# Moving weight splits, a scale computation and the query copy to other places of a software-pipelined gated layer

## The chip, the cores and the metric

The kernel runs on one core of one Trainium2 chip. The metric is the device time of one execution in microseconds; the figure for the kernel before is the median of three executions. A trace of one further execution was taken with the hardware profiler.

## The reference

One layer on `x` of shape (2, 2048, 512), with 128 context rows per batch:

```python
# cross attention, 16 heads of 32; masks (1 = keep) of batch and of query row
q = layernorm(x) @ Wq.T + bq;  k = ctx @ Wk.T + bk;  v = ctx @ Wv.T + bv
att = where(mask, q k^T / sqrt(32), -1e9)
x = x + tanh(g_xattn) * softmax(att) v
# gated experts: a shared one for all tokens, and the best 2 of 8 for each token
h = layernorm(x)
shared = (silu(h @ shared_gate) * (h @ shared_up)) @ shared_down
p = softmax(h @ router);  coef = p of the best two, else 0
routed = sum_e coef_e * (silu(h @ gate_e) * (h @ up_e)) @ down_e
x = x + tanh(g_ffn) * (routed + shared)
```

## The kernel before, in words

The 4096 tokens are 32 tiles of 128. A first pass takes each tile through layer norm, queries, attention, second norm, router and the shared expert, and lists the rows of each expert. A second pass runs the experts on 71 gathered tiles, a third adds up. The change touches the first pass alone.

**Split products.** f16 products with nearly f32 accuracy are made of halves: a weight matrix is scaled by a power of two (from its largest absolute value), cast to f16 by ACT (the high half), and DVE makes the low half as scaled weight minus high half. Each product is then three f16 matmuls.

**The pipeline of the first pass.** Each engine runs a program of its own, and semaphores order them. Iteration `it` works on several tiles, each at another stage: tile `it` (layer-norm statistics), `it-1` (normalised, L700), `it-2` (queries), `it-3` (scores and exponents), `it-4` (probabilities times values), `it-5` and `it-6` (attention output, second norm), `it-7` and later (router, ranks, shared expert). Iterations 0 to 23 ("the head") are written out, 24 to 31 are a counted loop with two iterations in its body, and the rest is written out again.

**Order on TensorE (PE) in one iteration.** `turn_probs(0)` (L1450), `scores(0)` (L1534), `shared_up` (L1508 to L1510, from iteration 8), `mix_values(0)` (L1558), `turn_probs(1)` and the transposes of the normalised tile (L1450), `shared_rest(0)` (gate products in odd iterations, down products, L1518 to L1520, in even ones), `mix_values(1)`, `turn_probs(2)`, `scores(2)`, `shared_rest(1)`, transposes for the second norm, `mix_values(2)`, `turn_probs(3)`, the queries (48 f16 matmuls, L1573 to L1575), `mix_values(3)`, then rank (L1647) and router products (L1458 to L1460). A head's scores go to PSUM; DVE adds the mask and takes the maximum (`maxima(k)`, L982), GpSimd (POOL) subtracts it (`shift(k)`, L586), ACT takes the exponent (`exponent(k)`, L685; the last four heads by L740), PE transposes the result and ACT copies it out (`take_probs(k)`, L678) as the weights of `mix_values(k)`. `normalise` (L994, L996) empties the bank that `mix_values` fills.

**Order on ACT in one iteration.** `take_probs(0)`, the normalised tile (L700), `take_probs(1)`, high half of the tile (L706), `exponent(0)`, router exponent (L712), in the loop the cast of one expert chunk (`split_high`, L801) and in the head `midway(it)`, `exponent(1)`, `take_probs(2)`, L727, `take_probs(3)`, in odd iterations L733, `exponent(2)`, the last exponents (L740), and q with its bias from PSUM to SBUF (L747). The next iteration's `scores(0)` needs L747, its `mix_values(0)` needs `take_probs(0)`.

**Order on DVE in one iteration.** `normalise(1)`, second norm, `maxima(0)`, ranks, attention residual, `maxima(1)`, low half of the tile (L1037), `normalise(0)`, in the head `midway(it)`, `maxima(2)`, `bn_stats` (L1046), in the loop the low half of an expert chunk (`split_low`, L1185), `maxima(3)`, small router steps, low half of the second-norm tile (L1087, which the router products need), first-norm statistics, shared-expert steps (L1097, L1103, L1111). `beside(it)` of an engine runs behind iteration `it`, in the head only.

**Scales.** Largest values of weight chunks are collected per partition in `peak`. `turn_peaks(k)` transposes it on PE, `top_peaks(k)` takes the maxima on DVE and puts them on a diagonal, `spread_peaks(k)` spreads them to all partitions by a matmul, `all_peaks(k)` copies them out, `scale_of` makes a scale of one. Set 2 is for the shared expert, set 3 for the experts.

Of the kernel before, what the change touches and what calls it, by code (L numbers as in the profile page):

```python
# [48 lines left out]
def build(nc, x, ctx_t, pad, sub, gates, wq_t, wk_t, wv_t, bq, bk, bv, router, w_gu, w_down, s_gu, s_down, out):  # L49
# [11 lines left out]
    with ExitStack() as ctx:  # L61
# [299 lines left out]
        SPREAD_AT = 256  # L361
        PEAK_BANK = {1: G_BANK, 2: U_BANK, 3: P_BANK}
# [11 lines left out]
        EXPERT_IT = 19  # L374
        SHARED_HI, SDOWN_HI, SMALL_HI, EXPERT_HI, DOWN_HI = 1, 3, 4, 5, 5 + EXPERT_CHUNKS
# [284 lines left out]
        def _(act):  # L660
# [11 lines left out]
            def body(J, v):  # L672
# [13 lines left out]

                n, j, u = tile(J, v, LD)
# [9 lines left out]
                if live(n, NT):  # L697
                    act.wait_ge(ln1_norm, n + 1)
                    need(act, xt_done, n - 1)
                    a.activation(xn[u], x_in[u], ACT.Identity, scale=norm[u][:, 1:2], bias=norm[u][:, 2:3]).then_inc(xn_ready, 1)  # L700
                take_probs(1)
# [11 lines left out]
                if isinstance(J, int):  # L713
                    midway(SPAN1 * J + v)
                else:
                    split_high(SPAN1 * J + v - HEAD1)
# [13 lines left out]
                if live(n, NT) and u == 1:  # L730
                    act.wait_ge(fu_done, j + 1)
                    need(act, f_h_lo_done, j)
                    a.activation(s_t, bank[G_BANK][:, :], ACT.Tanh, scale=half_back[:, :]).then_inc(f_act_ready, 1)  # L733
                exponent(2)
# [7 lines left out]
                n, j, u = tile(J, v, LQ)  # L742
                if live(n, NT):
                    act.wait_ge(q_done, n + 1)
                    need(act, s_done, group(n - 2, EC - 1))
                    for c in range(EC):
                        last = a.activation(q_t[u][:, c * P:(c + 1) * P], bank[0][:, c * P:(c + 1) * P], ACT.Identity,  # L747
                                            scale=w_back[:, 0:1], bias=bq_s[:, c:c + 1])
                    last.then_inc(q_ready, 1)
# [4 lines left out]
            def beside(it):  # L754
# [15 lines left out]
                if it == SHARED_IT + 2:  # L770
                    act.wait_ge(scale_set, 3)
                    a.activation(shared_halves(0)[0], slot(0), ACT.Copy, scale=w_scale[:, 5:6]).then_inc(prep_hi, 1)
# [11 lines left out]
            def midway(it):  # L784
                if it == SHARED_IT + 3:
                    a.activation(shared_halves(1)[0], slot(1), ACT.Copy, scale=w_scale[:, 5:6]).then_inc(prep_hi, 1)
                if it == SHARED_IT + 4:
                    act.wait_ge(scale_set, 4)
                    a.activation(swd[:, 0, :], sd_raw, ACT.Copy, scale=w_scale[:, 3:4]).then_inc(prep_hi, 1)
                if it == SHARED_IT + 5:  # L790
# [112 lines left out]
        def _(dve):  # L903
# [11 lines left out]
            def top_peaks(k):  # L915

                dve.wait_ge(peak_moved, 2 * k - 1)
                d.tensor_reduce(peak_top[:, :], bank[PEAK_BANK[k]][:, 0:P], AX.X, ALU.max).then_inc(scale_step, 1)
# [4 lines left out]
            def all_peaks(k):  # L923

                dve.wait_ge(peak_moved, 2 * k)
                d.tensor_copy(peak_all[:, :], bank[PEAK_BANK[k]][:, SPREAD_AT:SPREAD_AT + SPREAD_COLS]).then_inc(peak_read, 1)
# [31 lines left out]
            def keys_and_values():  # L958
# [5 lines left out]
                last.then_inc(kv_set, 1)  # L964
                dve.wait_ge(kv_mm, 2)
# [9 lines left out]
            def body(J, v):  # L975
# [65 lines left out]
                if isinstance(J, int):  # L1041
                    midway(SPAN1 * J + v)
                maxima(2)
# [3 lines left out]
                if not isinstance(J, int):  # L1047
                    split_low(SPAN1 * J + v - HEAD1)
# [39 lines left out]
                if isinstance(J, int) and SPAN1 * J + v == EXPERT_IT + 1:  # L1088
                    top_peaks(3)
                if isinstance(J, int) and SPAN1 * J + v == EXPERT_IT + 2:  # L1090
                    all_peaks(3)
                if live(n0, NT):
# [42 lines left out]
            def beside(it):  # L1135
# [5 lines left out]
                if it == 2:  # L1141
                    keys_and_values()
                if it == SHARED_IT + 1:
                    top_peaks(2)
                if it == SHARED_IT + 2:
                    all_peaks(2)
                    scale_of(5, 21, SMALL)
                    scale_of(3, 3, SMALL)
# [5 lines left out]
                if it == EXPERT_IT + 2:  # L1154
                    scale_of(1, 16, SMALL)
# [683 lines left out]
```

## Time and profile before

| | |
|---|---|
| median of three executions | 1083.66 us (1083.02 to 1087.26) |
| profiled execution, its own time | 1087.47 us |
| span of its instructions | 1085.7 us |
| mean granted TensorE clock | 0.968 of full |
| PE, DVE, ACT, POOL busy | 1008.5, 770.6, 501.9, 421.2 us |

The profiled execution lies above the median, at the upper end of the runs. A granted clock of 1.00 is 2.4 GHz; in a stretch in which part ran at 1.2 GHz the mean lies between 0.5 and 1. Busy time of PE counts modelled ends of pipelined matmuls.

### The profile page before, as it was taken

The page shows a single profiled execution, that of the slowest core. Times are in us where ns is not written, and L with a number is a line of the kernel's source. Part 1 is how long each engine was busy: PE and PEld are TensorE (multiplying, and loading weights), DVE is VectorE, ACT ScalarE, POOL GpSimd, SP SyncE. Part 2 cuts the span into 40 slices and gives each one's busy share as a digit, 9 for nine tenths or more (in the row PEclk, how much of TensorE's full clock was granted, in tenths as well). Part 3 has the DMA queues.
Part 4 walks back from the last instruction along what each step waited for, and adds up shares of the span by engine and source line. Part 5 has one row for each costly group of instructions (what it writes and reads, how often), then busy time and mean ns, then how long its engine had stood idle before and what let it go on. Part 6 is the DMA issues. An engine that isn't in the chain of part 4 may idle for free.

```text
span 1085.7 us, 30597 instructions
## 1 busy us (share of the span) xinstructions
PE 1008.5 (93%) x10160; PEld 768.7 (71%) x10161; DVE 770.6 (71%) x2796; ACT 501.9 (46%) x1011; POOL 421.2 (39%) x604
## 2 busy tenths in 40 slices
PE   5999999999999999999987999999999999889893
PEld 4788899999998888888875455555555555666672
DVE  4567899989977888887777766666666666255355
ACT  2356666556655666665543444444444443111110
POOL 4343465555555454554434222222222220353442
PEclk9787999999999999999999999999999999989997
DMA  9532356232332222332163333333333351476776
GB/s 371 214 108 91 102 174 248 70 101 92 111 112 100 64 92 80 110 110 99 51 217 83 109 110 112 115 116 115 116 116 116 116 155 59 143 265 212 272 243 232
DMA packets 78507, 149.81 MB, mean 138 GB/s; under 512 B 19856, under 2 KB 25104, under 8 KB 75600
## 3 DMA queue, kind: packets, MB, share of 16 engines
q1 hardware_dynamic: 46512, 67.58, 19.3%
q0 software_dynamic: 12848, 35.93, 11.2%
q10 hardware_dynamic: 19056, 45.10, 10.8%
q8 instruction: 56, 0.92, 0.3%
q14 instruction: 35, 0.29, 0.1%
HBM read 93.51 MB, written 55.05 MB: 137 GB/s over the span
## 4 chain that ended last, share of the span: by engine, by line
PE 77%; issue 7%; DVE 7%; ACT 3%; POOL 3%; DMA 1%; another core or an unknown queue 0%; SPq 0%; DVEq 0%; POOLq 0%; ACTq 0%
PE bank L1450 10%; PE bank L1458 8%; PE bank L1460 8%; PE bank L1459 8%; PE bank L1558 8%; PE bank L1534 5%; PE bank L1508 5%; PE bank L1510 5%; PE bank L1509 4%; PE bank L1575 2%; PE bank L1573 2%; PE bank L1574 2%; PE bank L1518 2%; PE bank L1519 2%; PE bank L1520 2%
## 5 line engine op out<-in xcount | busy, mean ns | idle before, releaser
L1509 PE MATMUL bank<-arena,weights 128*128 128x128 f16 x1024 | 179.7, 221 | 6.8 <-issue 6.8
L1510 PE MATMUL bank<-arena,weights 128*128 128x128 f16 x1024 | 179.7, 221 | 5.7 <-issue 5.3
L1508 PE MATMUL bank<-arena,weights 128*128 128x128 f16 x1024 | 180.1, 221 | 4.9 <-issue 4.2
L1450 PE MATMUL bank<-ident,arena 128*128 128x128 f32 (+1 forms) x1336 | 178.9, 270 | 2.6 <-DVE arena L1359 1.7
L629 POOL DMA_INDIRECT arena<-normed_rows,arena x71 | 68.6, 966 | 247.8 <-PE bank L1450 234.7
L1450 PEld LDWEIGHTS bank<-ident,arena 128*128 128x128 f32 (+1 forms) x1336 | 143.5, 141 | 23.5 <-issue 3.6
L586 POOL TENSOR_TENSOR arena<-arena 128x512 f32<-128x512 f32 x96 | 101.0, 1052 | 121.8 <-DVE arena L982 121.0
L1558 PE MATMUL bank<-arena 128*128 128x33 f32 x1024 | 136.0, 278 | 11.0 <-ACT arena L678 10.8
L1558 PEld LDWEIGHTS bank<-arena 128*128 128x128 f32 x1024 | 129.9, 198 | 18.2 <-ACT arena L678 15.8
L982 DVE CUSTOM_DVE_ANT_0 arena<-bank,arena 128x128 f32<-128x128 f32 x512 | 116.9, 284 | 27.5 <-PE bank L1534 25.8
L678 ACT ACTIVATE arena<-bank 128x512 f32<-128x512 f32 x128 | 75.8, 592 | 106.2 <-PE bank L1450 104.0
L1508 PEld LDWEIGHTS bank<-arena,weights 128*128 128x128 f16 x1024 | 100.9, 98 | 13.6 <-issue 7.3
L1458 PE MATMUL bank<-weights,arena 128*128 x284 | 107.7, 379 | 2.0 <-issue 1.5
L1509 PEld LDWEIGHTS bank<-arena,weights 128*128 128x128 f16 x1024 | 100.9, 99 | 11.1 <-issue 8.9
L1459 PE MATMUL bank<-weights,arena 128*128 x284 | 107.6, 379 | 0.0
L1460 PE MATMUL bank<-weights,arena 128*128 x284 | 107.6, 379 | 0.0
L1510 PEld LDWEIGHTS bank<-arena,weights 128*128 128x128 f16 x1024 | 100.9, 99 | 8.8 <-issue 8.7
L1370 DVE TENSOR_SCALAR arena<-bank,arena,w_back 128x512 f32<-128x512 f32 x71 | 57.5, 810 | 54.7 <-PE bank L1460 54.7
L1573 PE MATMUL bank<-arena 128*128 128x128 f16 x512 | 94.7, 228 | 1.4 <-DVE arena L1037 1.4
L1574 PE MATMUL bank<-arena 128*128 128x128 f16 x512 | 94.6, 228 | 0.0
L1575 PE MATMUL bank<-arena 128*128 128x128 f16 x512 | 94.4, 228 | 0.0
L640 POOL DMA_INDIRECT weights<-expert_rows,arena x60 | 57.9, 965 | 69.0 <-DVE weights L1420 51.9
(239 smaller groups left out, 2278.4 us busy)
## 6 DMA issues: line engine op xcount, KB each, us to landing
expert_rows<-arena ACTq DMA_DIRECT2D x71, 256.0 KB, 2.1
arena<-in_x SPq DMA_DIRECT2D x64, 256.0 KB, 3.0
x_rows<-arena SPq DMA_DIRECT2D x49, 256.0 KB, 2.1
arena<-x_rows SPq DMA_DIRECT2D x45, 256.0 KB
weights<-in_w_gu ACTq DMA_DIRECT2D x8, 1024.0 KB, 8.1
normed_rows<-arena SPq DMA_DIRECT2D x32, 256.0 KB
out<-weights ACTq DMA_DIRECT2D x32, 256.0 KB, 2.1
weights<-in_w_down ACTq DMA_DIRECT2D x4, 1024.0 KB, 14.5
```

The lines of the kernel that those rows point to most:

```text
L982: last = d.tensor_tensor_reduce(score[u][:, hh * T:(hh + 1) * T], bank[2 + k % 2][:, h * T:(h + 1) * T], mask_bias[u], 1.0, LOWEST, ALU.ad ...
L1450: last = t.transpose(dst[:, c * P:(c + 1) * P], src[:, c * P:(c + 1) * P], (ident16 if src.dtype == F16 else ident)[:, :])
L1458: t.matmul(dst, hi[:, rows], w_hi(c), start=(c == 0), stop=False)
L1459: t.matmul(dst, hi[:, rows], w_lo(c), start=False, stop=False)
L1460: last = t.matmul(dst, lo[:, rows], w_hi(c), start=False, stop=(c == chunks - 1))
L1508: t.matmul(at, shared(c, part, 0, dc), x_hi_c, start=(c == 0), stop=False)
L1509: t.matmul(at, shared(c, part, 0, dc), x_lo_c, start=False, stop=False)
L1510: last = t.matmul(at, shared(c, part, 1, dc), x_hi_c, start=False, stop=(c == EC - 1))
L1558: last = t.matmul(bank[A_BANK][:, at:at + D + 1], probs_t[k % 2][:, h * P:(h + 1) * P], vaug[:, u, k * HG + h, :], start=True, stop=True)
L1573: t.matmul(dst, wq[:, 0, at:at + P], x_hi[:, xs], start=(ci == 0), stop=False)
L1574: t.matmul(dst, wq[:, 0, at:at + P], x_lo[:, xs], start=False, stop=False)
L1575: last = t.matmul(dst, wq[:, 1, at:at + P], x_hi[:, xs], start=False, stop=(ci == EC - 1))
```

## The change

Five things are moved, and none is taken out.

1. In the loop, ACT's cast of an expert chunk moves from behind the router exponent to ahead of `take_probs(1)`, behind L700; DVE's low half moves from behind `bn_stats` to ahead of `maxima(2)`. In the head, ACT's `midway` moves with it.
2. The casts of the shared expert's weights on ACT come later by a step: the first leaves `beside(5)` for `midway(6)`, the second stays in an iteration of its own as `midway(7)`, the next two go to 8 and 9. Part of DVE's scale steps go from `beside(5)` to `beside(6)`.
3. The experts' scale (set 3) is made an iteration earlier: `whole_peaks` in iteration 19, transpose, diagonal, spread and read-back in iteration 20. It no longer uses the bank of `turn_probs` but the upper half of the bank of the up products, which is empty between `shared_up(0)` in an even iteration and `shared_up(1)` in the next; PE waits there for the read-back. PE's waits in `beside(20)` and `beside(21)` go.
4. In iterations up to 8, q (L747) goes ahead of `exponent(2)` and the last exponents on ACT.
5. The bias steps of keys and values on DVE are taken apart: keys in `beside(2)`, values in `beside(3)`.

```diff
@@ build
-        SPREAD_AT = 256
-        PEAK_BANK = {1: G_BANK, 2: U_BANK, 3: P_BANK}
+        SPREAD_AT = P
+        PEAK_BANK, PEAK_AT = {1: G_BANK, 2: U_BANK, 3: U_BANK}, {1: 0, 2: 0, 3: 2 * P}
@@ scalar: body
+                def queries_back():
+                    n, j, u = tile(J, v, LQ)
+                    if live(n, NT):
+                        act.wait_ge(q_done, n + 1)
+                        need(act, s_done, group(n - 2, EC - 1))
+                        for c in range(EC):
+                            last = a.activation(q_t[u][:, c * P:(c + 1) * P], bank[0][:, c * P:(c + 1) * P], ACT.Identity,
+                                                scale=w_back[:, 0:1], bias=bq_s[:, c:c + 1])
+                        last.then_inc(q_ready, 1)
...
                     a.activation(xn[u], x_in[u], ACT.Identity, scale=norm[u][:, 1:2], bias=norm[u][:, 2:3]).then_inc(xn_ready, 1)
+                if isinstance(J, int):
+                    midway(SPAN1 * J + v)
+                else:
+                    split_high(SPAN1 * J + v - HEAD1)
                 take_probs(1)
...
                     a.activation(r_exp, bank[1][:, 0:NX], ACT.Exp, scale=w_back[:, 4:5], bias=logit_neg, accum_out=r_sum).then_inc(r_exp_done, 1)
-                if isinstance(J, int):
-                    midway(SPAN1 * J + v)
-                else:
-                    split_high(SPAN1 * J + v - HEAD1)
                 exponent(1)
...
+                early = isinstance(J, int) and SPAN1 * J + v <= SHARED_IT + 5
+                if early:
+                    queries_back()
                 exponent(2)
...
-                n, j, u = tile(J, v, LQ)
-                if live(n, NT):
-                    act.wait_ge(q_done, n + 1)
...
+                if not early:
+                    queries_back()
@@ scalar: beside
-                if it == SHARED_IT + 2:
-                    act.wait_ge(scale_set, 3)
-                    a.activation(shared_halves(0)[0], slot(0), ACT.Copy, scale=w_scale[:, 5:6]).then_inc(prep_hi, 1)
@@ scalar: midway
                 if it == SHARED_IT + 3:
+                    act.wait_ge(scale_set, 3)
+                    a.activation(shared_halves(0)[0], slot(0), ACT.Copy, scale=w_scale[:, 5:6]).then_inc(prep_hi, 1)
+                if it == SHARED_IT + 4:
                     a.activation(shared_halves(1)[0], slot(1), ACT.Copy, scale=w_scale[:, 5:6]).then_inc(prep_hi, 1)
-                if it == SHARED_IT + 4:
+                if it == SHARED_IT + 5:
                     act.wait_ge(scale_set, 4)
                     a.activation(swd[:, 0, :], sd_raw, ACT.Copy, scale=w_scale[:, 3:4]).then_inc(prep_hi, 1)
-                if it == SHARED_IT + 5:
+                if it == SHARED_IT + 6:
                     act.wait_ge(prep_hi, SDOWN_HI + 1)
@@ vector: body
                 if isinstance(J, int):
                     midway(SPAN1 * J + v)
+                else:
+                    split_low(SPAN1 * J + v - HEAD1)
                 maxima(2)
...
                     d.bn_stats(stats2[u5], x1[u5]).then_inc(ln2_stats, 1)
-                if not isinstance(J, int):
-                    split_low(SPAN1 * J + v - HEAD1)
                 maxima(EC - 1)
...
                 if isinstance(J, int) and SPAN1 * J + v == EXPERT_IT + 1:
-                    top_peaks(3)
-                if isinstance(J, int) and SPAN1 * J + v == EXPERT_IT + 2:
                     all_peaks(3)
+                    scale_of(1, 16, SMALL)
@@ vector: beside
                 if it == 2:
-                    keys_and_values()
+                    key_rows()
+                if it == 3:
+                    value_rows()
...
                 if it == SHARED_IT + 2:
                     all_peaks(2)
                     scale_of(5, 21, SMALL)
+                if it == SHARED_IT + 3:
                     scale_of(3, 3, SMALL)
...
-                if it == EXPERT_IT + 2:
-                    scale_of(1, 16, SMALL)
+                if it == EXPERT_IT + 1:
                     scale_of(2, 17)
@@ vector: midway
+                if it == EXPERT_IT:
+                    whole_peaks((16, 8, 8 + EXPERT_CHUNKS), (17, 4, 4 + DOWN_CHUNKS))
                 if it == EXPERT_IT + 1:
-                    whole_peaks((16, 8, 8 + EXPERT_CHUNKS), (17, 4, 4 + DOWN_CHUNKS))
+                    top_peaks(3)
@@ tensor: body
                 shared_up(0)
+                if isinstance(J, int) and SPAN1 * J + v == EXPERT_IT + 1:
+                    turn_peaks(3)
+                if isinstance(J, int) and SPAN1 * J + v == EXPERT_IT + 2:
+                    pe.wait_ge(peak_read, 3)
                 shared_up(1)
...
                 mix_values(3)
                 if isinstance(J, int) and SPAN1 * J + v == EXPERT_IT + 1:
-                    turn_peaks(3)
-                if isinstance(J, int) and SPAN1 * J + v == EXPERT_IT + 2:
                     spread_peaks(3)
@@ tensor: beside
-                if it == EXPERT_IT + 1:
-                    pe.wait_ge(diag_ready, 3)
-                if it == EXPERT_IT + 2:
-                    pe.wait_ge(peak_read, 3)
```

`SHARED_IT` is 3, `EXPERT_IT` is 19, `HEAD1` is 24, `SPAN1` is 2. `J` is a number in written-out iterations and a register in the loop.

## Rows read from the trace of the kernel before

**Rows 1.** The page, busy time and share of the span by engine.
```profile
PE 1008.5 (93%) x10160; PEld 768.7 (71%) x10161; DVE 770.6 (71%) x2796; ACT 501.9 (46%) x1011; POOL 421.2 (39%) x604
```
**Rows 2.** Stretches: iterations 4, 5, 6 and the loop; columns as headed.
```profile
core 0: us, PE busy (x) PEld busy (x) DVE busy (x) ACT busy (x) POOL busy (x), PEclk, DMA share, GB/s
42.38:61.16 18.78, 17.62 (x136) 16.41 (x135) 8.23 (x40) 8.72 (x20) 5.68 (x9) 0.64 0.43 158
61.16:73.36 12.20, 11.47 (x137) 10.50 (x135) 10.32 (x46) 7.47 (x17) 5.68 (x9) 1.00 0.75 239
73.36:94.92 21.56, 19.58 (x150) 18.30 (x150) 13.40 (x63) 12.67 (x22) 7.38 (x13) 0.60 0.23 78
361.46:497.00 135.54, 128.29 (x1636) 115.64 (x1638) 114.19 (x526) 89.88 (x176) 68.69 (x104) 1.00 0.30 96
```
**Rows 3.** Waits of PE in the loop: total us, times, longest us.
```profile
PE bank L1647 <- DVE arena L1087: 3.8, 5, 1.0
PE bank L1558 <- ACT arena L678: 2.3, 3, 0.8
```
**Rows 4.** Timeline of ACT, iterations 28 and 29: start us, us, instruction [idle before].
```profile
431.72 0.81 ACT L700 ACTIVATE arena<-arena 128x512 f32<-128x512 f32 x1 [0.56 <-POOL arena L612]
...
436.94 1.99 ACT L801 ACTIVATE weights<-weights,w_scale  x1
...
450.12 0.60 ACT L678 ACTIVATE arena<-bank 128x512 f32<-128x512 f32 x1 [1.67 <-PE bank L1450]
```
**Rows 5.** Timeline of DVE, iteration 28.
```profile
436.07 0.42 DVE L996 TENSOR_TENSOR arena<-bank,arena 128x256 f32<-128x256 f32 x1
437.63 0.29 DVE L982 CUSTOM_DVE_ANT_0 arena<-bank,arena 128x128 f32<-128x128 f32 x1 [1.14 <-PE bank L1534]
...
439.35 2.64 DVE L1185 SCALAR_TENSOR_TENSOR weights<-weights,w_scale  x1 [0.17 <-issue]
```
**Rows 6.** Timeline of PE: waits in the head, then iteration 28.
```profile
44.16 1.16 PE L1534 MATMUL bank<-arena 32*128 32x128 f32 x16 [1.16 <-ACT arena L747]
...
74.44 1.16 PE L1534 MATMUL bank<-arena 32*128 32x128 f32 x16 [0.45 <-ACT arena L747]
77.12 1.92 PE L1558 MATMUL bank<-arena 128*128 128x33 f32 x8 [1.52 <-ACT arena L678]
...
103.07 1.25 PE L1558 MATMUL bank<-arena 128*128 128x33 f32 x8 [1.02 <-ACT arena L678]
...
119.34 0.86 PE L1558 MATMUL bank<-arena 128*128 128x33 f32 x6 [0.92 <-ACT arena L678]
...
434.82 0.97 PE L1558 MATMUL bank<-arena 128*128 128x33 f32 x8
...
439.99 1.08 PE L1558 MATMUL bank<-arena 128*128 128x33 f32 x8 [0.79 <-ACT arena L678]
```
**Rows 7.** Timeline of ACT, from iteration 5 to 6.
```profile
71.20 0.63 ACT L685 ACTIVATE arena<-arena 128x512 f32<-128x512 f32 x1 [0.82 <-POOL arena L586]
71.73 1.27 ACT L740 ACTIVATE arena<-arena 128x128 f32<-128x128 f32 x4
72.91 1.48 ACT L747 ACTIVATE arena<-bank,bq_s,w_back 128x128 f32<-128x128 f32 x4
74.59 2.00 ACT L772 ACTIVATE weights<-weights,w_scale 128x2048 f16<-128x2048 f32 x1 [0.20 <-DVE w_scale L943]
```
**Rows 8.** Iterations 20 to 22: waits of PE, then timelines of DVE and PE.
```profile
PE bank L1558 <- ACT arena L678: 1.1, 1, 1.1
PE bank L1508 <- DVE arena L1103: 0.4, 1, 0.4
PE bank L1450 <- DVE peak_diag L921: 0.4, 1, 0.4
...
313.60 0.42 DVE L996 TENSOR_TENSOR arena<-bank,arena 128x256 f32<-128x256 f32 x1
315.03 1.03 PE L1558 MATMUL bank<-arena 128*128 128x33 f32 x8
...
329.85 0.14 DVE L931 TENSOR_SCALAR w_back<-peak_all 128x1 f32<-128x1 f32 x1
```

More of the change, by code:

```diff
@@ L374, in build @@
         EXPERT_IT = 19
+        assert (EXPERT_IT + 1) % 2 == 0
         SHARED_HI, SDOWN_HI, SMALL_HI, EXPERT_HI, DOWN_HI = 1, 3, 4, 5, 5 + EXPERT_CHUNKS
@@ L741, in body @@
                     last.then_inc(exp_done, 1)
-                n, j, u = tile(J, v, LQ)
-                if live(n, NT):
-                    act.wait_ge(q_done, n + 1)
[L745 to L749, printed above, removed]
+                if not early:
+                    queries_back()
             def load_expert(i):
@@ L917, in top_peaks @@
                 dve.wait_ge(peak_moved, 2 * k - 1)
-                d.tensor_reduce(peak_top[:, :], bank[PEAK_BANK[k]][:, 0:P], AX.X, ALU.max).then_inc(scale_step, 1)
+                d.tensor_reduce(peak_top[:, :], bank[PEAK_BANK[k]][:, PEAK_AT[k]:PEAK_AT[k] + P], AX.X, ALU.max).then_inc(scale_step, 1)
                 scales[0] += 1
@@ L925, in all_peaks @@
                 dve.wait_ge(peak_moved, 2 * k)
-                d.tensor_copy(peak_all[:, :], bank[PEAK_BANK[k]][:, SPREAD_AT:SPREAD_AT + SPREAD_COLS]).then_inc(peak_read, 1)
+                at = PEAK_AT[k] + SPREAD_AT
+                d.tensor_copy(peak_all[:, :], bank[PEAK_BANK[k]][:, at:at + SPREAD_COLS]).then_inc(peak_read, 1)
                 dve.wait_ge(peak_read, k)
@@ L956, in query_weights, with key_rows @@
                 d.scalar_tensor_tensor(wq[:, 1, :], wq_raw, w_scale[:, 0:1], wq[:, 0, :], ALU.mult, ALU.subtract).then_inc(prep_lo, 1)
-            def keys_and_values():
+            def key_rows():
                 dve.wait_ge(small_in, 96)
@@ L964, in keys_and_values, with value_rows @@
                 last.then_inc(kv_set, 1)
+            def value_rows():
                 dve.wait_ge(kv_mm, 2)
@@ L1465, in turn_peaks @@
                 pe.wait_ge(peak_set, k)
-                t.transpose(bank[PEAK_BANK[k]][:, 0:P], peak[:, :], ident[:, :]).then_inc(peak_moved, 1)
+                t.transpose(bank[PEAK_BANK[k]][:, PEAK_AT[k]:PEAK_AT[k] + P], peak[:, :], ident[:, :]).then_inc(peak_moved, 1)
             def spread_peaks(k):
                 pe.wait_ge(diag_ready, k)
-                t.matmul(bank[PEAK_BANK[k]][:, SPREAD_AT:SPREAD_AT + SPREAD_COLS], ones_f[:, :], peak_diag[:, 0:SPREAD_COLS],
+                at = PEAK_AT[k] + SPREAD_AT
+                t.matmul(bank[PEAK_BANK[k]][:, at:at + SPREAD_COLS], ones_f[:, :], peak_diag[:, 0:SPREAD_COLS],
                          start=True, stop=True).then_inc(peak_moved, 1)
```

## The prediction

> **What bounds the kernel now.** I read the page first: TensorE (PE) is busy 93% of the span, VectorE (DVE) 71%, ScalarE (ACT) 46% [rows 1]. So a change pays only where PE stands still or runs at the lower of its two clock levels. The edits all lie in the first pass (iterations 0 to 35), so I cut that into stretches next [rows 2]. Two things are to be seen there. Iteration 5 took 12.20 us at a granted clock of 1.00; iteration 4, the same work, took 18.78 us at 0.64, and iteration 6 21.56 us at 0.60: with much of it at the low level (1.2 instead of 2.4 GHz) an iteration costs 6 to 9 us more. The counted loop (iterations 24 to 31) took 135.54 us at full clock, of which PE was busy 128.29. Then I asked who PE waits for in the loop: 3.8 us in five waits of L1647 for DVE's L1087 and 2.3 us in three waits of L1558 for ACT's L678 [rows 3], 6.1 us together. The ACT and DVE timelines of iterations 28 and 29 [rows 4, 5], PE's gaps [rows 6] and ACT's order in the head [rows 7] give the causes; iterations 20 to 22 are read last [rows 8].
>
> **The loop.** Each iteration ACT casts an expert chunk (L801, 1.99 us) behind the router exponent, so that exponent(1) and take_probs(2) come after it, and mix_values(2) on PE waits 0.79 us for it at 439.99 [rows 4, 6]. DVE makes the low half (L1185, 2.64 us) behind bn_stats, so the last maxima and everything to L1087 come that much later; PE's rank and router products wait for L1087 [rows 3]. The change moves both up. ACT's cast goes behind L700, where ACT now idles before take_probs(1), 1.67 us in iteration 29 [rows 4]. DVE's goes behind normalise(0), where DVE idles 1.14 us for the scores [rows 5]. From the rows: in iteration 28 L700 ends at 432.53, the cast at about 434.5, take_probs(1) at 435.0, and mix_values(1), which started at 434.82 behind the shared down product, is late by 0.2; in iteration 29 take_probs(1) ran at 450.12 and has its slack of 1.67 us and the gate product's time behind it. As the waits at L1087 go, the chain that feeds L700 runs earlier against PE too, so I take 0 to 0.2 us per pair. On DVE the low half starts at 436.5, behind L996, instead of at 439.35, and the idle 1.14 us fills: maxima(2) then runs behind it, and what follows, L1087 with it, ends some 0.9 to 1.1 us earlier, as much as the longest of the five waits. Queued behind the low half are maxima(2), POOL's shift(2) and ACT's exponent(2); shift(2) and exponent(2) would come some 2 us later than now, but the exponents that end the iteration wait for the last maxima and q for the queries, and both of these come behind still. Gain: the whole 6.1 us, with bounds of 3 (the even iterations' wait moves to mix_values(1)) and 6.7 (the issue gaps behind the waits go too).
>
> **The scale of the experts' weights.** Today's transpose, spread and read-back stretch over the ends of iterations 20 and 21 and cost PE 0.38 us (DVE's diagonal), 0.39 (L1103 behind the read-back) and 1.07 (ACT stands at a wait for the scale, take_probs(0) is late) [rows 8]: 1.84 us. After it, the transpose and the diagonal hide in iteration 20, where DVE idles before maxima(2) as in the loop [rows 5]. The read-back and two scales (each five small instructions one behind another, L931 the first with 0.14 us: I take 0.8 us each) move to the end of iteration 20 and stand ahead of L996, which frees the bank for mix_values(0). In place of the maximum and the diagonal (0.6 us) that is 0.2 + 0.8 + 0.8, so L996 ends not at 314.02 but at about 315.3, while mix_values(0) would start at 315.03 - 0.38 = 314.65 [rows 8]: a new wait of 0.7 us. Gain 1.1 us, bounds 0.3 and 1.8.
>
> **The head, iterations 3 to 9.** Removed: in iteration 6 PE waits 0.45 us for q and 1.52 us for take_probs(0) (L678), which stands behind a 2.00 us cast (L772); in 7 and 8 mix_values(2) waits 1.02 and 0.92 us behind a cast, as in the loop [rows 6, 7]. That is 3.9 us. Added, first, by q ahead of the exponents: q cannot start before the queries end, the exponents need not wait for them. After the queries ACT now does q (1.48 us), exponent(2) (0.63), four exponents (1.27) [rows 7] and only then take_probs(0) (0.60, as in [rows 4]); starts overlap by 0.1, so mix_values(0) can start 3.7 us after the queries. PE comes to it 1.5 + 1.1 us after them (q, then scores of 1.16 us [rows 6]), so it waits 1.05 us. Where a router product lies between (iteration 7) it waits 0.85; in 8 and 9 a shared up product covers it. Iterations 4, 5, 6 and 7 pay: 4.0 us. Added, second, by the casts behind L700: here no shared product covers mix_values(1) before iteration 9, and with L700 (0.81), cast (2.0) and take_probs(1) (0.6) behind take_probs(0) [rows 4, 7], against 2.1 us of PE work (mix_values(0) 1.03 [rows 8], eight transposes as much), it waits 1.25 us in 6 and 7 and about 0.5 in 8: 3.0 us at full clock, none at the low level, where PE's work there takes twice as long. Splitting keys and values frees DVE for 1.3 us before the first scores, but those end only then: 0.1 us. Net gaps: between +1.6 (half of the second kind hidden by a low clock) and +3.1; I take +2.
>
> **The clock in the head.** It fell after each gap that adjoined scores (44.16, 77.12) and after 103.07, not after 119.34 [rows 6], and rose only in the f16 queries. The 3.5 us stretch of waits and scores in iteration 6 goes, one of 2.2 us comes in each of 5, 6 and 7. Iterations 4 and 6 show what a fall costs, 6 to 9 us less the gap. I take one more short low stretch, +2 us, between -8.5 (iteration 6 stays at full clock) and +10 (two more falls). The Trainium skill, "TensorE: Matmul & The Clock Gate", section "Part 4: PE-mode transpose", says that transposes do not count as PE activity for the clock as other matmuls do. The trace agrees in part: at the low level the transposes of iteration 4 did not raise the clock and the queries did; by that rule each of the new stretches, which lie among transposes, brings a fall, as in the second rival below.
>
> **Sum.** The profiled execution took 1087.47 us (span 1085.7). It gives 1087.5 - 6.1 - 1.1 + 2 + 2 = 1084.3, so -3.2 us. That execution stands 3.8 us above the median, 1083.66; I take that to be other falls of the clock in the head, and subtract from the median: 1080.4. What a measurement can tell from no change is about 0.5%, 5.4 us.
>
> **Rivals.**
> 1. The head gains: without the 1.52 us wait iteration 6 keeps the full clock and the new gaps cause no other fall; head -4, time 1083.66 - 7.2 - 4 = 1072.5. For it: 119.34, a gap of 0.92 us without a fall. Against: 44.16, a fall after 1.16 us beside scores. Chance 0.25.
> 2. The clock falls in each of 5, 6 and 7: head +10, 1086.5. For it: each new gap adjoins scores, as at 44.16. Against: 119.34 again. Chance 0.17.
> 3. Slower: in the loop the cast takes the place of the wait it removed. If L700 does not come earlier with PE (POOL's chain ahead of it sets it), take_probs(1) makes mix_values(1) late in every iteration, at worst the 1.25 us of the uncovered head, 10 us in eight; then -6.1 - 1.1 + 4 + 10 = +6.8, 1090.5. From 0.4 us per iteration it eats the gain (3.2 / 8), from 1.1 us it is slower by over 0.5%. For it: iteration 28 has no slack by today's rows. Against: 29 has slack. Chance 0.10.
>
> **How the numbers follow.** The forecast of 1080.4 has 0.48, with its own range of 1077 to 1084.5 (loop 3 to 6.7, scale 0.3 to 1.8, gaps +1.6 to +3.1, one short fall more or none). Under 1078.2 counts as faster: rival 1 and a quarter of the forecast, 0.37. Over 1089.1 is slower: half of rival 3 and a sixth of rival 2, 0.08. The rest, 0.55, is within 0.5%. The range holds half of rival 1 and most of rival 2: 1073 to 1088.
>
> **What would show it.** In the loop: no wait of L1647 for L1087 and none of mix_values(2) for L678 over 0.3 us, 129 to 131 us in place of 135.54. At iterations 20 to 22: the three waits gone, one of 0.5 to 1 us at mix_values(0) for L996. In the head: waits of about 1 us at mix_values(0) in 4 to 7 and at mix_values(1) in 6 and 7, and low-clock stretches in one iteration more. The prediction is wrong if the loop does not shrink, or if PE's new waits in the head are not there or change the clock by more than one stretch.

## The result, and the profile after

The changed kernel is slower: 1097.70 us median of ten executions (1094.14 to 1103.85) against 1083.38 us (1080.62 to 1091.19) on the same chip, a ratio of 1.0125 with a 95% interval of 1.0096 to 1.0155. Forecast was 1080.4, range 1073 to 1088. The prediction has the wrong sign and the time lies outside its range. Ratios here and below leave out executions in a slower state, so they are not exactly quotients of the medians shown.

The changed kernel's profiled execution took 1099.79 us, span 1098.0, 12.3 us longer than that of before. To see where, both traces are cut at the first scores product of iterations 3, 9, 20, 24, 32 and 34 (iteration 3 is the first with scores). All stretches below, of every kernel, are cut so. Line numbers have moved: in the changed kernel L587 is shift, L679 take_probs, L686 exponent, L694 q from PSUM to SBUF, L1007 normalise, L1199 the low half of an expert chunk, L1549 scores, L1573 mix_values.

| stretch | before | after | difference |
|---|---|---|---|
| iterations 3 to 8 (head) | 93.02 | 98.61 | +5.6 |
| 9 to 19 | 171.25 | 171.27 | 0.0 |
| 20 to 23 (scale) | 65.02 | 63.65 | -1.4 |
| 24 to 31 (loop) | 135.31 | 139.61 | +4.3 |
| 32 and 33 | 34.04 | 37.20 | +3.2 |
| ahead of 3 and behind 33 | 587.08 | 587.69 | +0.6 |

The windows of the changed kernel: iterations 4, 5, 6 and 7, then 20 to 23, the loop, iteration 28 and iteration 29 alone, then 32 and 33. Columns as in [rows 2].

```profile
core 0: us, PE busy (x) PEld busy (x) DVE busy (x) ACT busy (x) POOL busy (x), PEclk, DMA share, GB/s
42.55:59.74 17.19, 16.05 (x133) 14.77 (x133) 8.74 (x43) 7.79 (x18) 5.70 (x9) 0.70 0.47 171
59.74:76.94 17.20, 16.16 (x134) 14.88 (x135) 10.36 (x48) 7.79 (x18) 6.15 (x10) 0.70 0.52 165
76.94:96.42 19.48, 18.14 (x148) 16.75 (x148) 13.36 (x63) 10.17 (x20) 6.93 (x11) 0.65 0.26 86
96.42:116.41 19.99, 17.89 (x152) 16.68 (x151) 13.05 (x58) 10.43 (x22) 6.25 (x10) 0.66 0.12 40
...
302.20:365.85 63.65, 62.75 (x821) 57.55 (x820) 51.82 (x277) 37.40 (x85) 36.35 (x58) 1.00 0.30 96
...
365.85:505.46 139.61, 132.61 (x1632) 120.85 (x1632) 113.70 (x526) 88.83 (x176) 75.76 (x105) 0.95 0.29 94
433.02:454.42 21.40, 19.06 (x186) 16.74 (x187) 15.38 (x70) 11.14 (x22) 14.69 (x20) 0.84 0.31 103
454.42:470.15 15.73, 15.69 (x222) 15.03 (x223) 13.34 (x64) 11.20 (x22) 5.28 (x8) 1.00 0.14 50
505.46:542.66 37.20, 34.76 (x409) 31.84 (x409) 23.80 (x130) 18.08 (x42) 19.12 (x27) 0.91 0.20 67
```

Two readings. Iteration 5, which before ran at 1.00 and took 12.53 us by this cut (12.20 by that of [rows 2]), now runs at a mean of 0.70 and takes 17.20; all of 4 to 7 are between 0.65 and 0.70. And the loop splits in two: odd iterations gained (29 takes 15.73, before it took 17.03), 28 takes 21.40 where it took 16.82; 26 and 30 take 19.88 and 19.66. POOL's busy time in the loop rose from 68.69 [rows 2] to 75.76 us, although no work was given to it: that is the first sign of the cause.

PE's waits in the changed kernel, in the loop and then in iterations 20 to 22 (total us, times, longest):

```profile
PE bank L1573 <- ACT arena L679: 6.7, 3, 2.2
...
PE bank L1573 <- DVE arena L1007: 0.9, 1, 0.9
```

The five waits for the low half of x2 (L1087 before, L1098 now) and the three of 0.8 us [rows 3] are gone. In the loop three of 2.24 us at `mix_values(2)` stand in their place, in iterations 26, 28 and 30. PE's waits in the head and that of iteration 28, from the timeline of PE:

```profile
42.55 1.16 PE L1549 MATMUL bank<-arena 32*128 32x128 f32 x16 [1.16 <-ACT arena L694]
44.71 0.52 PE L1573 MATMUL bank<-arena 128*128 128x33 f32 x3 [1.00 <-ACT arena L679]
61.90 0.41 PE L1573 MATMUL bank<-arena 128*128 128x33 f32 x2 [1.00 <-ACT arena L679]
79.10 0.52 PE L1573 MATMUL bank<-arena 128*128 128x33 f32 x3 [1.00 <-ACT arena L679]
82.18 0.64 PE L1573 MATMUL bank<-arena 128*128 128x33 f32 x2 [0.34 <-ACT arena L679]
98.58 0.52 PE L1573 MATMUL bank<-arena 128*128 128x33 f32 x3 [1.00 <-ACT arena L679]
101.66 0.64 PE L1573 MATMUL bank<-arena 128*128 128x33 f32 x2 [1.10 <-ACT arena L679]
121.62 0.63 PE L1573 MATMUL bank<-arena 128*128 128x33 f32 x4 [0.83 <-ACT arena L679]
...
445.14 1.71 PE L1573 MATMUL bank<-arena 128*128 128x33 f32 x8 [2.24 <-ACT arena L679]
```

What makes iteration 28 wait is seen on three timelines of the changed kernel, POOL, DVE and ACT in this order (start, length, instruction, idle before it and what ended it):

```profile
438.44 1.06 POOL L587 TENSOR_TENSOR arena<-arena 128x512 f32<-128x512 f32 x1
439.58 0.67 POOL L594 TENSOR_SCALAR arena<-arena 128x128 f32<-128x128 int32 x1
440.43 2.51 POOL L597 TENSOR_TENSOR arena<-arena,pad_keep 128x128 f32<-128x128 f32 x1 [0.18 <-POOL arena L594]
442.91 1.03 POOL L587 TENSOR_TENSOR arena<-arena 128x512 f32<-128x512 f32 x1
...
440.27 2.35 DVE L1199 SCALAR_TENSOR_TENSOR weights<-weights,w_scale  x1
442.54 0.28 DVE L993 CUSTOM_DVE_ANT_0 arena<-bank,arena 128x128 f32<-128x128 f32 x1
...
443.97 0.63 ACT L686 ACTIVATE arena<-arena 128x512 f32<-128x512 f32 x1 [3.48 <-POOL arena L587]
444.51 0.58 ACT L679 ACTIVATE arena<-bank 128x512 f32<-128x512 f32 x1
```

Between shift(0) at 438.44 and shift(1) at 442.91 POOL makes the mask of the next tile. Its product L597 is 128x128 and takes 0.46 us in iterations 24 and 25. Here it starts 0.16 us after DVE's low half L1199 and ends 0.3 us after it: 2.51 us, as it takes in 26 (2.50) and 30 (2.52). (In 27, 29 and 31 it takes 0.90 us, beside another DVE instruction, the attention residual L1043; PE has no wait there.) So shift(1) is late, ACT stands 3.48 us for it in exponent(1), take_probs(2) (L679) comes behind that, and PE waits.

### The profile page after: what moved, and what is told of

Read it like the earlier page. It is cut to its first block, busy times and chain, and to the rows that moved or that the text cites. A ratio compares the mean times of both kernels' runs of the same rounds, so it can differ in the third digit from the quotient of the medians.

```text
span 1098.0 us, 30598 instructions
## 1 busy us (share of the span) xinstructions
PE 1023.7 (93%) x10160; PEld 784.4 (71%) x10161; DVE 771.8 (70%) x2796; ACT 500.3 (46%) x1011; POOL 431.5 (39%) x604
## 4 chain that ended last, share of the span: by engine, by line
PE 78%; issue 6%; DVE 6%; ACT 3%; POOL 3%; DMA 1%; another core or an unknown queue 1%; SPq 0%; POOLq 0%; ACTq 0%; DVEq 0%
PE bank L1464 11%; PE bank L1573 9%; PE bank L1472 8%; PE bank L1474 8%; PE bank L1473 8%; PE bank L1549 5%; PE bank L1523 4%; PE bank L1524 4%; PE bank L1525 4%; PE bank L1590 3%; PE bank L1588 3%; PE bank L1589 3%; PE bank L1533 2%; PE bank L1534 2%; PE bank L1535 2%
## 5 line engine op out<-in xcount | busy, mean ns | idle before, releaser
L1524 PE MATMUL bank<-arena,weights 128*128 128x128 f16 x1024 | 182.8, 223 | 8.6 <-issue 8.4
L1525 PE MATMUL bank<-arena,weights 128*128 128x128 f16 x1024 | 182.9, 223 | 4.3 <-issue 3.9
L1523 PE MATMUL bank<-arena,weights 128*128 128x128 f16 x1024 | 183.0, 223 | 2.7 <-issue 2.6
L1464 PE MATMUL bank<-ident,arena 128*128 128x128 f32 (+1 forms) x1336 | 183.1, 274 | 1.7 <-DVE arena L1373 1.7
L1464 PEld LDWEIGHTS bank<-ident,arena 128*128 128x128 f32 (+1 forms) x1336 | 146.8, 143 | 22.4 <-issue 3.1
L587 POOL TENSOR_TENSOR arena<-arena 128x512 f32<-128x512 f32 x96 | 101.0, 1053 | 155.2 <-DVE arena L993 154.7
L1573 PE MATMUL bank<-arena 128*128 128x33 f32 x1024 | 140.2, 283 | 16.4 <-ACT arena L679 15.4
L1573 PEld LDWEIGHTS bank<-arena 128*128 128x128 f32 x1024 | 134.6, 204 | 23.4 <-ACT arena L679 19.4
L679 ACT ACTIVATE arena<-bank 128x512 f32<-128x512 f32 x128 | 75.8, 592 | 102.0 <-PE bank L1464 98.4
L1523 PEld LDWEIGHTS bank<-arena,weights 128*128 128x128 f16 x1024 | 102.0, 100 | 12.2 <-issue 5.3
L1524 PEld LDWEIGHTS bank<-arena,weights 128*128 128x128 f16 x1024 | 102.0, 100 | 10.1 <-issue 8.0
L1525 PEld LDWEIGHTS bank<-arena,weights 128*128 128x128 f16 x1024 | 102.0, 100 | 9.0 <-issue 9.0
L1588 PE MATMUL bank<-arena 128*128 128x128 f16 x512 | 98.3, 233 | 1.4 <-DVE arena L1048 1.4
L1589 PE MATMUL bank<-arena 128*128 128x128 f16 x512 | 98.0, 233 | 0.0
L1590 PE MATMUL bank<-arena 128*128 128x128 f16 x512 | 97.7, 232 | 0.0
```

Source lines behind the costliest of these rows:

```text
L1464: last = t.transpose(dst[:, c * P:(c + 1) * P], src[:, c * P:(c + 1) * P], (ident16 if src.dtype == F16 else ident)[:, :])
L1523: t.matmul(at, shared(c, part, 0, dc), x_hi_c, start=(c == 0), stop=False)
L1524: t.matmul(at, shared(c, part, 0, dc), x_lo_c, start=False, stop=False)
L1525: last = t.matmul(at, shared(c, part, 1, dc), x_hi_c, start=False, stop=(c == EC - 1))
L1573: last = t.matmul(bank[A_BANK][:, at:at + D + 1], probs_t[k % 2][:, h * P:(h + 1) * P], vaug[:, u, k * HG + h, :], start=True, stop=True)
L1588: t.matmul(dst, wq[:, 0, at:at + P], x_hi[:, xs], start=(ci == 0), stop=False)
```

## The experiments

Theory A: DVE's moved low half, which reads two tensors of SBUF, and POOL's mask product hold each other off, and all that POOL has behind the product comes late. Rival B: ACT's cast behind xn (the normalised tile, L700 before) makes the exponents late. Theory C, for the head: q ahead of the exponents brings the falls of the clock; rival D: the casts behind xn bring them.

**1. DVE's low half put back (low_back).**
```diff
-                    split_low(SPAN1 * J + v - HEAD1)
                 maxima(2)
                 ...
                     d.bn_stats(...)
+                if not isinstance(J, int):
+                    split_low(SPAN1 * J + v - HEAD1)
```


> The changed kernel with one edit undone: DVE's low half of the experts' weights stands behind bn_stats again, as before; ACT's cast stays behind xn. Theory A (DVE's moved low half runs while POOL is between shift(0) and shift(1) in its 26, 28 and 30, the mask step takes 2.51 us for 0.46, shift(1) and exponent(1) are late and PE waits 2.24 us at mix_values(2)): the three waits of 2.24 us are gone, the mask step takes some 0.46 us in every iteration, and its 24 to 31 fall from 139.6 to about 133 us (before less the 2.3 us that ACT's cast cost there); whole kernel about 1091. Theory B (ACT's cast moved behind xn makes the exponents late): the three waits stay, its 24 to 31 stay at 139 to 140, whole kernel about 1098.

1096.56 us median, ratio to before 1.0102 (1.0046 to 1.0157). The three waits are gone and L597 takes 0.454 to 0.462 us in all eight iterations: rival B falls by its waits. But the loop took 141.92 us, not 133, and the whole kernel lies near the 1098 of rival B. PE's waits there, from its trace:

```profile
PE bank L1664 <- DVE arena L1098: 7.2, 8, 1.2
PE bank L1464 <- issue: 0.5, 3, 0.2
PE bank L1573 <- ACT arena L679: 0.4, 2, 0.2
```

The early cast alone did take ACT's waits from 2.3 [rows 3] to 0.4 us, and DVE's rose from 3.8 to 7.2: PE only came sooner to a later thing. Two of these waits (1.03 and 1.18 us) were followed by half-rate clock, 13.7 us of it in the loop. Of the 6.6 us over the loop of before 0.9 are gaps of PE (8.1 for 7.3) and 5.7 its busy time, at 0.95 for 1.00.

**2. POOL's mask steps moved behind shift(1) (mask_late).**
```diff
                 shift(0)
+                shift(1)
                 n, j, u = tile(J, v, LS - 1)
                 ...
                     g.tensor_tensor(mask_bias[u], sub_bias, pad_keep[:, u, :], ...)
-                shift(1)
```


> The changed kernel with POOL's two mask steps moved from between shift(0) and shift(1) to behind shift(1); DVE and ACT keep the changed order. Theory A (the collision is of DVE's low half with POOL's mask step, and only what POOL has behind it was late): shift(1) ends before the low half begins, the waits of 2.24 us at mix_values(2) are gone, and its 24 to 31 take 126 to 128 us (eight times 15.7 to 15.9); whole kernel about 1085, or 1082 if the falls of PE's clock in its 32 and 33 go with the waits. Theory B (any DVE low half ahead of maxima(2) makes shift(2), exponent(2) and so mix_values(3) or the next scores late, wherever the mask step stands): a wait of 1 to 2 us appears at another place of the even iterations, and its 24 to 31 stay above 133; whole kernel 1091 or more.

1083.39 us, ratio 0.9980 (0.9953 to 1.0008); the loop took 126.80 us at clock 1.00 and PE's waits in it are 0.2 us. First its window of the loop, then POOL in iteration 28:

```profile
368.59:495.39 126.80, 125.99 (x1633) 114.49 (x1633) 112.13 (x526) 89.27 (x176) 76.40 (x105) 1.00 0.31 103
...
439.64 2.60 POOL L595 TENSOR_SCALAR arena<-arena 128x128 f32<-128x128 int32 x1
442.42 0.46 POOL L598 TENSOR_TENSOR arena<-arena,pad_keep 128x128 f32<-128x128 f32 x1 [0.18 <-POOL arena L595]
```

The collision is still there: now the first mask step (0.67 us elsewhere) takes 2.60 us beside the low half at 439.36. But nothing behind it is urgent, and it costs nothing. Theory A holds in its place and in its size.

**3. Same place, same time, one SBUF tensor read (one_input).** This kernel leaves out the remainder that is the low half of the experts' weights (its low half is zero).
```diff
-                d.scalar_tensor_tensor(lo, raw(i), w_scale[:, 1:2], hi, ALU.mult, ALU.subtract)
+                d.tensor_reduce(peak[:, 40:41], raw(i), AX.X, ALU.max, ...)
                 ...
+                d.tensor_scalar(lo, hi, 0.0, None, ALU.mult)    # behind bn_stats
```


> The changed kernel, whose low half of an expert's weights in the loop is left out: in its place, ahead of maxima(2), DVE takes the largest value of the same 128x2048 raw weights (one tensor read, some 2.28 us as such instructions take in its 12 to 19), and behind bn_stats it writes zeros as the low half. So DVE is busy at the same place for the same time, but reads one SBUF tensor for two. Theory A in the form that the two engines hold each other off where both want the port that DVE's second tensor comes through: the mask step takes its 0.46 us beside it, shift(1) is on time, and the waits of 2.24 us at mix_values(2) in its 26, 28 and 30 are gone. Rival (POOL is late because DVE is busy, by order or by a semaphore): the mask step or shift(1) is still 2 us late and the waits stay.

One profiled run, 1100.96 us. In iteration 26 the reduction stood beside three instructions of POOL; DVE's row first, then POOL's:

```profile
408.90 2.28 DVE L1201 TENSOR_REDUCE peak<-weights 128x1 f32 x1
...
409.22 0.45 POOL L597 TENSOR_TENSOR arena<-arena,pad_keep 128x128 f32<-128x128 f32 x1 [0.18 <-POOL arena L594]
409.63 1.04 POOL L587 TENSOR_TENSOR arena<-arena 128x512 f32<-128x512 f32 x1
410.62 0.46 POOL L601 TENSOR_TENSOR arena<-arena,pad_bias 128x128 f32<-128x128 f32 x1
```

None of them is longer than usual, and no wait of 2.24 us is left. So DVE's being busy is not what held POOL. In the other iterations the reduction met POOL's L587 or L601, with the same outcome. The loop took 133.47 us, 6.7 more than in mask_late: the extra instruction behind bn_stats brings back 3.0 us of waits for the low half of x2, and PE's busy time is 3.8 us longer, at 0.97 granted for 1.00.

The reduction also writes one column where the low half writes 2048, so this run alone leaves open whether the second input or the output matters. The trace of the kernel before answers that. Six times its mask product (L596) began inside DVE's L1032, which reads two SBUF tensors: it took 0.90 to 0.93 us and ended 0.31 us behind it. Five times it began inside L1037, which writes f16 as the low half does but has one of its two inputs in PSUM: it took 0.45 to 0.46 us. One of each, DVE first:

```profile
97.93 1.37 DVE L1032 SCALAR_TENSOR_TENSOR arena<-arena,gate 128x512 f32<-128x512 f32 x1
98.72 0.90 POOL L596 TENSOR_TENSOR arena<-arena,pad_keep 128x128 f32<-128x128 f32 x1
...
35.17 0.69 DVE L1037 SCALAR_TENSOR_TENSOR arena<-bank,arena 128x512 f16<-128x512 f32 x1
35.49 0.46 POOL L596 TENSOR_TENSOR arena<-arena,pad_keep 128x128 f32<-128x128 f32 x1
```

So it is the second SBUF input that holds POOL.

**4. DVE's low half moved alone, from the kernel before (dve_loop).**
```diff
+                else:
+                    split_low(SPAN1 * J + v - HEAD1)
                 maxima(2)
                 ...
-                if not isinstance(J, int):
-                    split_low(SPAN1 * J + v - HEAD1)
```


> The kernel before with one edit: DVE's low half ahead of maxima(2); ACT's cast stays behind the router's exponent. The low half then waits for the cast and starts at about the time at which it starts in the kernel before, when POOL is done with the mask step and shift(1). Theory A (what hurts is the meeting with the mask step, which the early cast makes possible): no wait of 2.24 us, the mask step takes 0.46 us in all iterations, PE's waits for the low half of x2 (3.8 us) go, those for ACT (2.3 us) stay, and its 24 to 31 take about 131.5 us. Rival (the low half ahead of maxima(2) hurts by itself, maxima(2) being some 4 us late): a new wait, and its 24 to 31 take 135 us or more.

One profiled run, 1101.53 us; the loop took 145.16 us at clock 0.92. No collision (the mask product took 0.46 us throughout), but also not the 131.5 expected: the time is that of the rival, and the waits went the other way round. PE's waits for ACT's take_probs, which were to stay, fell from 2.3 to 0.2 us; those for L1087, which were to go, grew. DVE's waits and PE's in that loop:

```profile
DVE weights L1185 <- ACT weights L801: 10.7, 7, 2.1
...
PE bank L1647 <- DVE arena L1087: 6.4, 7, 1.4
```

DVE stands 1.5 us a time for the cast, which now comes later than DVE's turn. All gaps of PE together are as before (7.2 for 7.3 us), in single waits of up to 1.4 us for 1.0; the 9.9 us more are PE's busy time, at 0.92 for 1.00. So in the one trace of each, either move alone made the loop longer (141.92 and 145.16 us for 135.31), mostly by the clock; together they are worth it, once POOL's step is out of the way.

**5. q behind the exponents again (q_late).**
```diff
-                early = isinstance(J, int) and SPAN1 * J + v <= SHARED_IT + 5
+                early = False
```


> The changed kernel with q's four drains behind the last exponents in every iteration, as before; the casts of the shared weights in the head stay behind xn, and the loop is the changed one. Theory C (q ahead of the last exponents makes take_probs(0) late by 1.0 us in its 4 to 7, and PE's clock falls behind each of these waits): the waits of 1.0 us at mix_values(0) are gone, the waits for q at the scores of the head return (3.9 us in sum before), the half-rate stretches of the head shrink from 51 us to 41 or less, and its 3 to 8 fall from 98.6 to about 94; whole kernel about 1093. Theory D (the casts behind xn do it): its 3 to 8 stay at 97 to 100 and the clock still falls in its 5, 6 and 7; whole kernel about 1098.

1083.71 us, ratio 0.9959 (0.9925 to 0.9994), with the loop's collision still in it. The head fell to 88.73 us. Theory C holds, with twice the size expected, and the whole kernel is 9 us under the 1093 expected.

**6. q ahead of the exponents alone (cast_back):** mask_late with ACT's casts and DVE's scale and value rows in the head at their old places.
```diff
                 if isinstance(J, int):
-                    midway(SPAN1 * J + v)       # behind xn
                 ...
                 exponent(0)
                 ...
+                if isinstance(J, int):
+                    midway(SPAN1 * J + v)       # behind the router's exponent
```


> The changed kernel with POOL's mask steps behind shift(1) and with the casts of the shared weights (and DVE's scale and value rows) in the head at their old places; q stays ahead of the last exponents in the head. Theory C (q early makes the wait of 1.0 us at mix_values(0) and brings the falls of the clock by itself): the four waits of 1.0 us stay in its 4 to 7, its 3 to 8 take 96 us or more, whole kernel 1080 to 1085. Theory D (q early only hurts together with the casts behind xn): its 3 to 8 take 93 us or less, whole kernel 1072 to 1076.

1099.37 us against 1092.23 on that chip, ratio 1.0042 (1.0011 to 1.0073): the whole gain of the repaired loop is lost to q, and the kernel is slower than the 1080 to 1085 us expected. PE's waits of 1.00 us at `mix_values(0)` stay in its iterations 4, 5 and 7, and that of 6 is 2.89. The head's windows (columns as in [rows 2]), one from each of four kernels: q_late; cast_back; and, both with q late and the loop repaired, head_back and mask_q (below).

```profile
32.67:121.40 88.73, 81.97 (x829) 75.95 (x828) 66.30 (x309) 51.88 (x107) 35.78 (x57) 0.81 0.33 111
```
```profile
32.62:132.48 99.86, 89.73 (x829) 82.74 (x828) 67.17 (x310) 51.66 (x104) 37.94 (x58) 0.74 0.30 101
```
```profile
33.30:123.95 90.65, 82.36 (x829) 75.96 (x828) 66.93 (x310) 53.66 (x108) 40.03 (x58) 0.81 0.32 108
```
```profile
32.85:125.39 92.54, 86.65 (x828) 80.29 (x827) 66.65 (x309) 51.88 (x107) 39.24 (x57) 0.76 0.31 105
```

Read length and clock together: the shorter heads are those at 0.81, with PE busy 82 us, the long one is at 0.74, and mask_q lies between. Over all twelve traces, the five with q early took 98.6 to 101.9 us (mean 100.2), the seven with q late 83.7 to 93.0 (mean 89.8): 10.4 us apart, with no overlap. The ratios of whole kernels say the same: head_back differs from cast_back by q alone (0.9914 and 1.0042), mask_q from mask_late too (0.9878 and 0.9980), which is 1.3 and 1.0%, 14 and 11 us.

**7. The whole, put together (head_back, mask_q; then once more as casts_in_place and casts_behind_xn).** Both have the loop's two moves, the scale's part and POOL's mask steps behind shift(1), and q late. head_back has the head's casts where they were, mask_q has them behind xn.
Against the changed kernel, mask_q has these two edits, and head_back ACT's `midway` of experiment 6 (with its casts and DVE's rows one iteration earlier) besides:
```diff
                 shift(0)
+                shift(1)
                 ...
-                shift(1)
                 ...
-                early = isinstance(J, int) and SPAN1 * J + v <= SHARED_IT + 5
+                early = False
```


> The kernel before with the loop's part (ACT's cast behind xn, DVE's low half ahead of maxima(2)), the scale's part, and POOL's mask steps behind shift(1); the head's part (q ahead of the last exponents, the casts of the shared weights behind xn, DVE's scale and value rows one iteration later) is left as before. If the three parts add up without a new clash: head as before (93.0 us in its 3 to 8), its 20 to 23 63.6 us (65.0 before), its 24 to 31 126 to 128 us (135.3 before), whole kernel 1073 to 1076. If PE, freed from its waits, only meets the next late thing in the loop: its 24 to 31 131 or more and the whole 1078 or more.

> The changed kernel with two edits: POOL's mask steps behind shift(1), and q's drains behind the last exponents in every iteration; the casts of the shared weights stay behind xn. If the two repairs add up: head (its 3 to 8) 89 to 91 us, its 20 to 23 63.65, its 24 to 31 126.7 us; whole kernel 1066 to 1073 us, the fastest so far. If the casts behind xn bring nothing by themselves, it stands within 0.3% of the kernel that leaves the head as before (1075.3 us median).

> The same kernel as mask_q (POOL's mask steps behind shift(1), q late, the casts of the shared weights in the head behind xn), on one chip with the next one, to tell whether the moved casts bring anything. If they do (the head's waits for ACT are 2 us less): 2 to 3 us faster than casts_in_place. If the head's time is set by how long PE's clock is at half rate and that does not hang on these casts: the two within 3 us of each other, either way round, and both 9 to 13 us under the kernel before.

> The same kernel as head_back (the head as before; loop and scale as changed, POOL's mask steps behind shift(1)), on one chip with casts_behind_xn. Expected as there: 9 to 13 us under the kernel before, and within 3 us of the other if the moved casts bring nothing.

| kernel | median, us | before, same chip | ratio (95% interval) | head | loop |
|---|---|---|---|---|---|
| head_back | 1075.32 | 1084.61 | 0.9914 (0.9864 to 0.9964) | 90.65 | 126.66 |
| mask_q | 1080.16 | 1092.23 | 0.9878 (0.9832 to 0.9924) | 92.54 | 126.90 |
| casts_in_place | 1076.65 | 1085.39 | 0.9903 (0.9860 to 0.9947) | 90.61 | 126.69 |
| casts_behind_xn | 1071.64 | 1085.39 | 0.9873 (0.9827 to 0.9919) | 83.71 | 126.75 |

Both are faster than the kernel before, by about 1%, in two comparisons each; the changed kernel, by its own ratio of 1.0125, stands some 2% above them (it was not timed on the same chip). By themselves the moved casts can't be told from nothing: the kernel with them came out lower both times, by 5.0 us on one chip where 2 to 3 or nothing was expected, but the intervals overlap, and mask_q and casts_behind_xn, the same program, had heads of 92.54 and 83.71 us in two executions. The last window is that of casts_behind_xn, at clock 0.88:

```profile
32.37:116.08 83.71, 76.03 (x828) 69.91 (x827) 66.11 (x309) 51.82 (x107) 39.09 (x57) 0.88 0.35 118
```

## Why the prediction was wrong, point by point

**The loop: wrong in sign, by the list of what is queued behind the low half.** The prediction named "maxima(2), POOL's shift(2) and ACT's exponent(2)" as what comes late. It left out what POOL does at that very time between shift(0) and shift(1). It took DVE's idle 1.14 us [rows 5] as free, and asked only who waits for DVE, not who runs beside it. Forecast -6.1 us; measured +4.3. The parts of it: by the traces of before and mask_late the moves without the collision are worth -8.5 (135.31 to 126.80: PE's waits, all gaps counted, fell from 7.3 to 0.8, and its busy time from 128.06 to 125.99); against mask_late, PE's gaps in the changed kernel are 7.0 us for 0.8, 6.2 more, nearly all of it the three new waits; and its busy time is 132.61 for 125.99, 6.6 more, at 0.95 granted for 1.00. -8.5 + 6.2 + 6.6 = +4.3. So the gain was undersized too: its bound was 6.7. The waits that the prediction said would go did go, and no `mix_values(1)` came late, so the third rival (slower, by the cast) did not happen: the slower outcome came by another way. The sign of it stood in the trace of before: a mask product of 0.90 us for 0.46 beside an instruction with two SBUF inputs.

The Trainium skill, "SBUF — State Buffer", sections "SBUF: two separate sides" and "Who interferes with whom", states that a DVE instruction with two SBUF inputs contends with a GpSimd (POOL) instruction that reads SBUF, that the one that starts first keeps the shared ports for its whole length while the other fully blocks, and that an instruction of one SBUF input outside the two-port modes does not contend. The traces agree on each point: 2.51 us for 0.46 beside the low half, 0.45 beside the reduction. They also show the other order: where POOL's shift(2) ran first and had 0.5 to 0.6 us left, the low half took 2.64 to 2.75 us (before, low_back), where it began alone 2.35 (dve_loop).

**The scale: right.** Forecast -1.1 (0.3 to 1.8) with a new wait of 0.7 us at `mix_values(0)`; measured -1.4, wait 0.86. All ten traces with this part had 63.6 to 63.7 us there, the two without it 65.02.

**The head's waits: right.** Forecast 1.05 us at `mix_values(0)` in 4, 5 and 6 and 0.85 in 7; measured 1.00 in all four. At `mix_values(1)`: forecast 1.25 in 7, less in 6 at the low clock, 0.5 in 8; measured 1.10, 0.34, 0.83. PE's listed waits in iterations 3 to 8 rose from 7.6 to 9.3 us: +1.7, forecast +2 (1.6 to 3.1).

**The head's clock: wrong in size.** "I take one more short low stretch, +2 us." By this step each of the iterations 5, 6 and 7 might keep full clock behind a gap of 1 us; none did. In the profile the clock is the rest, 5.6 - 1.7 = 3.9 us, about what PE's busy time shows (85.23 before, 89.31 after). But the head of before was at the upper end of what it does (93.02; 90.65, 89.43 and 90.61 in head_back, dve_loop and casts_in_place), and with the means of all traces q early costs 10.4 us. That is the second rival (head +10, given 0.17), not the forecast; what the prediction drew there from the Trainium skill, "TensorE: Matmul & The Clock Gate", section "Part 4: PE-mode transpose", a fall in each of the new stretches, is what the traces show: in all five with q early the clock fell in each of iterations 4 to 7. No run separates that rule from the waits themselves.

**Not in the sum at all: iterations 32 and 33.** 34.04 to 37.20 us, at clock 0.91 for 1.00. PE waits for q by 0.99 us at the scores of 33 (0.68 before) and by 1.30 at the next ones, just behind the stretch (1.27 before); the clock fell after both, where before it did not. Other kernels took 33.2 to 38.7, and mask_q and casts_behind_xn, one program, 35.61 and 33.86. The prediction put nothing there and gave no reason; what decides stays open.

**Sum.** In the profiles -1.4 + 4.3 + 5.6 + 3.2 + 0.6 = +12.3; in the medians +14.3. The difference fits a head of before that is usually shorter than the 93.02 us profiled, but the executions of the medians were not traced.

## What to carry to other kernels

When an instruction with two SBUF inputs moves on DVE, list what POOL runs during its new place, not only what waits for DVE: the later of the two stands still, and so does all that is queued behind it, but if the urgent step is put ahead of the blocked one the collision costs nothing. Price two moves that feed each other (cast and remainder) as a pair, since here each alone only passed the wait on. Where the trace shows falls of PE's clock behind gaps of about 1 us, price a new gap of that size by what those falls cost, not by its own length.

## What the runs showed that was not expected

A blocked instruction shows no wait: POOL's product is drawn as 2.51 us of work. Busy time that rises with no work added (POOL 68.69 to 75.76 us in the loop) is the sign to look for, and a minimum, median and maximum of 456, 905 and 2524 ns for one shape.

Of waits near 1 us some are followed by a fall of PE's clock and some aren't: 1.04 us in the loop of before was not, nor 1.02 us in one iteration of low_back, while 1.03 and 1.18 us there were, as were all four of 1.00 at `mix_values(0)` of the changed head. One program in two executions (mask_q and casts_behind_xn) waited 1.86 and 1.89 us ahead of the scores of iteration 4, and in the first the clock fell at once, in the second not in that iteration. So neither the length of a gap nor its place decides alone; what else does stays open.
